# Two masked attention layers on eight cores: own rows by halves, idle matmuls at the start, the split of y by DMA, and a bank of its own for the last tile's sums

**Profiler page.** One profiled execution on the slowest core, in us unless ns is written; L12 is line 12 of the kernel. 1 busy time (PEld: TensorE's weight loads), 2 busy tenths in 40 slices (PEclk: granted clock), 3 DMA queues, 4 the chain that ended last, 5 costly groups with the idle time before them and its releaser, 6 DMA issues.

```text
span 121.2 us, 3346 instructions; the slowest of 8 cores (119.9 to 121.2 us)
## 1 busy us (share of the span) xinstructions
PE 105.9 (87%) x1018; PEld 88.9 (73%) x1018; DVE 107.2 (88%) x261; ACT 89.0 (73%) x219; POOL 40.2 (33%) x50
## 2 busy tenths in 40 slices
PE   0037999999999999899999959699999999999980
PEld 0025275397998899789999948499899867769980
DVE  0599999999999999959879997999899899999982
ACT  1229997999999989999999943799769944455000
POOL 5256642333594237920004910733003920000000
PEclk9999999999999999999999999999999999999997
DMA  2699999999999954282700000000000000000002
GB/s 50 171 268 339 303 262 284 274 334 335 322 333 357 343 197 125 97 191 68 243 5 3 0 0 0 0 5 0 0 8 0 0 5 0 0 8 0 0 5 87
DMA packets 7893, 15.22 MB, mean 126 GB/s; under 512 B 579, under 2 KB 4804, under 8 KB 6852
## 3 DMA queue, kind: packets, MB, share of 16 engines
q1 hardware_dynamic: 7440, 14.62, 39.4%
q10 hardware_dynamic: 436, 0.39, 0.9%
HBM read 14.75 MB, written 0.26 MB: 124 GB/s over the span
## 4 chain that ended last, share of the span: by engine, by line
PE 72%; DVE 9%; issue 7%; DMA 5%; ACT 3%; SPq 1%; DVEq 1%; ACTq 0%
PE O L436 15%; PE S L409 9%; PE S L411 8%; PE S L410 8%; PE O L441 7%; PE O L445 7%; PE O L443 6%; PE S L399 6%; DMA rows<-x_keys 5%; DVE squares_x L672 2%; ACT wts L552 2%; DVE rows L651 2%; PE T L336 1%; DVE wts L756 1%; PE T L366 1%
## 5 line engine op out<-in xcount | busy, mean ns | idle before, releaser
L552 ACT ACTIVATE wts<-S,key_scale 128x256 f32<-128x256 f32 (+1 forms) x104 | 45.9, 541 | 14.5 <-PE S L411 7.9
L756 DVE TENSOR_TENSOR wts<-adj,wts 128x1024 f32<-128x1024 f32 x28 | 33.6, 1219 | 2.6 <-ACT wts L559 1.5
L409 PE MATMUL S<-q_T,keys 128*128 128x256 f16 (+1 forms) x96 | 27.8, 290 | 1.8 <-ACT wts L552 1.0
L411 PE MATMUL S<-q_T,keys 128*128 128x256 f16 (+1 forms) x96 | 27.9, 290 | 0.0
L410 PE MATMUL S<-q_T,keys 128*128 128x256 f16 (+1 forms) x96 | 27.9, 290 | 0.0
L436 PE MATMUL O<-rows,wts 128*128 128x129 f32 x224 | 26.4, 275 | 0.2 <-DVE wts L756 0.2
L436 PEld LDWEIGHTS O<-rows,wts 128*128 128x128 f32 x224 | 25.7, 191 | 0.6 <-issue 0.4
L445 PE MATMUL O<-vals,wts_lo 128*128 128x129 f16 x144 | 25.2, 219 | 0.0
L443 PE MATMUL O<-vals,wts 128*128 128x128 f16 x144 | 25.2, 218 | 0.0
L441 PE MATMUL O<-vals,wts 128*128 128x129 f16 x144 | 25.2, 221 | 0.0
L930 POOL TENSOR_TENSOR roots<-moments,neg_half 128x4 f32<-128x4 f32 x16 | 17.2, 1100 | 23.3 <-DVE squares_x L672 12.5
(11 more groups left out here) (80 smaller groups left out, 133.3 us busy)
## 6 DMA issues: line engine op xcount, KB each, us to landing
adj<-adjT SPq DMA_DIRECT2D x8, 1024.0 KB, 19.4
y_rows<-y_keys SPq DMA_DIRECT2D x8, 256.0 KB, 5.3
y_T<-yT SPq DMA_DIRECT2D x8, 256.0 KB, 5.2
rows<-x_keys SPq DMA_DIRECT2D x7, 256.0 KB, 6.4
out<-x_res ACTq DMA_DIRECT2D x2, 128.0 KB, 1.8
x_res<-x_own SPq DMA_DIRECT2D x1, 128.0 KB, 3.1
x_res<-x_own ACTq DMA_DIRECT2D x1, 128.0 KB, 3.3
w_T<-WT SPq DMA_DIRECT2D x1, 64.0 KB, 2.8
```

Of the source, the lines that this page charges most:

```text
L409: nc.tensor.matmul(o, k[:, 0, :], q[:, 0, :], start=True, stop=False)
L411: last = nc.tensor.matmul(o, k[:, 1, :], q[:, 0, :], start=False, stop=True)
L552: last = nc.scalar.activation(e[:, c], S[i % 2][:, c], ACT.Exp if layer else ACT.Tanh, scale=key_scale[layer][:, t0 + j:t0 + j + 1])
L756: nc.vector.tensor_tensor(tiles(wts[i % SLOTS]), a, tiles(e), ALU.mult).then_inc(wts_ready, 1)
```

**Starting point.**

| | before |
|---|---|
| time, median of 3 (lowest to highest) | 122.83 us (122.52 to 123.8) |
| the profiled execution: its own time | 122.77 us |
| its span on the slowest core | 121.2 us |
| PE (TensorE matmul) busy | 105.9 us, 87% |
| PEld (TensorE weight load) busy | 88.9 us, 73% |
| DVE (VectorE) busy | 107.2 us, 88% |
| ACT (ScalarE) busy | 89.0 us, 73% |
| POOL (GpSimd) busy | 40.2 us, 33% |
| moved by DMA | 15.22 MB |

**Reference program.**

```python
h = max(layernorm(x), 0)                       # x: 4096 x 128, float32
A = h @ h.T / (|h| |h|.T)                      # cosines of all pairs of rows
A = exp(tanh(A * b / 8) * 8) * adj             # adj: 4096 x 4096 of zeros and ones
x = x + (A / rowsum(A)) @ h @ W.T + bias       # layer 0
h = max(layernorm(x), 0)
cos = l2norm(h) @ l2norm(y).T                  # y: 4096 x 128
P = softmax(cos where adj is 1)
x = x + 0.5 * (P @ y) + 0.5 * h                # layer 1
```

**Patch.**

- Own rows: the 512 own rows are loaded tile by tile on two queues. Statistics, centring, squares, inverse lengths, queries, transposes and copies go by halves of two tiles. The first half's squares and queries are on ScalarE, the second half's on VectorE.
- Idle matmuls: 18 matmuls of 256 columns on zeros stand at the head of TensorE's order, 12 and 6 more behind the matmul that spreads bias and b. All write into S[1].
- y: GpSimd's queue issues DMAs that read float32 and write the high half of the transposed y in float16. An engine writes the negated high half into the place of the low half (ScalarE for four groups of the transposed y, VectorE for the rest), and a second DMA of the same data with an add makes the low half. For the rows of y ScalarE's cast stays, and only the low half is made by negation and an adding DMA.
- Layer 0's group 6 is split too, as group 7 was.
- In layer 1 the sums of tiles 0 to 2 share one bank and tile 3 has the other. The last step ends with three tiles and then one, and their stores go through different queues.
- There are 6 slots of weights instead of 5, some waits are asked once for a group, and all places in the tables are new.

```diff
-SPLIT = (7,)
+SPLIT = (6, 7)
...
-SLOTS = 5
+SLOTS = 6
...
+YT_BY_DMA = (0, 1, 2, 3, 4, 5, 6, 7)
+Y_BY_DMA = (0, 1, 2, 3, 4, 5, 6, 7)
+WARM_FIRST = 18
+WARM_AGAIN = (12, 6, 0, 0)
...
-    keep_warm=[None, None, None, None],
...
+    keep_warm=[1, 2, None, None],
...
+        LAST = SUB - 1
+        sum_of = lambda layer, u: (O[:, u // LAST, u % LAST * (D + 1):(u % LAST + 1) * (D + 1)] if layer else
+                                   sums(u // HALF)[:, u % HALF, :])
+        opens_bank = lambda layer, u: u in ((0, LAST) if layer else (0, HALF))
         sums = lambda h: O[:, h, 0:HALF * (D + 1)].rearrange("p (u c) -> p u c", u=HALF)
+
+        part_of = lambda k: slice(LAST, SUB) if k else slice(0, LAST)
...
+
+            def store(k):
+                sp.wait_ge(res_ready, k + 1)
+                sp.dma_start(*stored_part(k)).then_inc(stored, 16)
+
+            for h in range(2):
+                sp.dma_start(x_res[:, h * HALF, :], x_own[h * HALF]).then_inc(own_in[h], 16)
...
+            def turn_q0(h):
+                pe.wait_ge(q0_f[h], 1)
+                for u in range(HALF):
+                    last = nc.tensor.transpose(turned_q0(h)[:, u * P:(u + 1) * P], q_f[:, h * HALF + u, :], ident[:, :])
                 last.then_inc(q0_turned, 1)
...
             def keep_warm(n):
 
                 for k in range(n):
-                    nc.tensor.matmul(O[:, 0, FREE:512], idle[:, 0:P], idle[:, 0:512 - FREE], start=True,
-                                     stop=True, skip_group_check=True)
...
+            def square_own(h):
+                act.wait_ge(x_h[0], h + 1)
+                for u in range(h * HALF, (h + 1) * HALF):
+                    last = nc.scalar.activation(squares["own"][:, u, :], rows[:, u, 0:D], ACT.Square,
+                                                accum_out=moments[:, 0, 1, u:u + 1])
+                last.then_inc(own_ss[h], 1)
+
+            def make_q0(h):
+                act.wait_ge(own_inv, h + 1)
+                for u in range(h * HALF, (h + 1) * HALF):
+                    last = nc.scalar.activation(q_f[:, u, :], rows[:, u, 0:D], ACT.Relu,
+                                                scale=roots[:, 0, 1, u:u + 1])
+                last.then_inc(q0_f[h], 1)
+
+            def copy_q0(h):
+                act.wait_ge(q0_turned, h + 1)
+                nc.scalar.activation(q32_T[:, halfq(h)], turned_q0(h), ACT.Copy, scale=UNIT).then_inc(q0_ready, 1)
+
+            def split_q0(h):
+                act.wait_ge(q0_turned, h + 1)
+                nc.scalar.activation(q_T[0][:, 0, halfq(h)], turned_q0(h), ACT.Copy, scale=UNIT).then_inc(q0_hi, 1)
 
             def split_yT(g):
                 act.wait_ge(yT_in[g], 16)
-                nc.scalar.activation(keys[1][:, 0, cols(g)], y_T[:, g % YT_SLOTS, :], ACT.Copy).then_inc(yT_hi, 1)
...
+            def negate_yT(g):
+                act.wait_ge(yT_in[g], 16)
+                nc.scalar.activation(keys[1][:, 1, cols(g)], keys[1][:, 0, cols(g)], ACT.Copy, scale=-1.0).then_inc(
+                    yT_negated[g], 1)
...
-            act.dma_start(x_res[:, GT // 2:GT, :], x_own[:, GT // 2:GT, :]).then_inc(x_in_rest, 16)
+            for h in range(2):
+                act.dma_start(x_res[:, h * HALF + 1, :], x_own[h * HALF + 1]).then_inc(own_in[h], 16)
...
+            def stats_own(h):
+
+                dve.wait_ge(own_in[h], 32)
+                nc.vector.bn_stats(mv[:, half(h), :].rearrange("p u c -> p (u c)"),
+                                   x_res[:, half(h), :].rearrange("p u d -> p d u")).then_inc(own_mv, 1)
...
+            def square_own(h):
+                dve.wait_ge(x_h[0], h + 1)
+                for u in range(h * HALF, (h + 1) * HALF):
+                    last = nc.vector.scalar_tensor_tensor(
+                        out=squares["own"][:, u, :], in0=rows[:, u, 0:D], scalar=0.0, in1=rows[:, u, 0:D],
+                        op0=ALU.max, op1=ALU.mult, accum_out=moments[:, 0, 1, u:u + 1])
+                last.then_inc(own_ss[h], 1)
...
+            def make_q0(h):
+                dve.wait_ge(own_inv, h + 1)
+                for u in range(h * HALF, (h + 1) * HALF):
+                    last = nc.vector.tensor_scalar(q_f[:, u, :], rows[:, u, 0:D], roots[:, 0, 1, u:u + 1], None,
+                                                   ALU.mult)
+                last.then_inc(q0_f[h], 1)
...
+            def negate_yT(g):
+                dve.wait_ge(yT_in[g], 16)
+                nc.vector.tensor_scalar(keys[1][:, 1, cols(g)], keys[1][:, 0, cols(g)], -1.0, None,
+                                        ALU.mult).then_inc(yT_negated[g], 1)
...
+            def negate_y(g):
+                dve.wait_ge(y_hi, g + 1)
+                nc.vector.tensor_scalar(vals[1][:, 1, group(g), 0:D], vals[1][:, 0, group(g), 0:D], -1.0, None,
+                                        ALU.mult).then_inc(y_negated, 1)
...
 
-            def finish(h):
-                dve.wait_ge(*((products_done, last_of[1, h] + 1) if h else (half_done, 1)))
-                nc.vector.reciprocal(inv_sum[:, 1, half(h)], sums(h)[:, :, D]).then_inc(out_sum, 1)
-                dve.wait_ge(out_sum, h + 1)
-                dve.wait_ge(base_ready, h + 1)
-                for u in range(HALF):
-                    v = h * HALF + u
-                    last = nc.vector.scalar_tensor_tensor(out=res[:, v, :], in0=sums(h)[:, u, 0:D],
-                                                          scalar=inv_sum[:, 1, v:v + 1], in1=base[:, v, :],
+            def finish(k):
+
+                if k == 0:
+                    dve.wait_ge(base_ready, 2)
+                    dve.wait_ge(tiles_done, 1)
+                else:
+                    dve.wait_ge(products_done, NS)
+                sums_1 = O[:, k, 0:(D + 1) * (1 if k else LAST)].rearrange("p (u c) -> p u c", c=D + 1)
+                nc.vector.reciprocal(inv_sum[:, 1, part_of(k)], sums_1[:, :, D]).then_inc(out_sum, 1)
+                dve.wait_ge(out_sum, k + 1)
+                for u in range(SUB)[part_of(k)]:
+                    last = nc.vector.scalar_tensor_tensor(out=res[:, u, :], in0=sum_of(1, u)[:, 0:D],
+                                                          scalar=inv_sum[:, 1, u:u + 1], in1=base[:, u, :],
                                                           op0=ALU.mult, op1=ALU.add)
                 last.then_inc(res_ready, 1)
 
@@ -853,16 +956,22 @@
                     mask(i)
                 for i in due(VECTOR_AT["low"], beat):
...
+            def cast_yT(g):
+                pool.dma_start(keys[1][:, 0, cols(g)], yT[g]).then_inc(yT_in[g], 16)
+
+            def add_yT(g):
+                pool.wait_ge(yT_negated[g], 1)
+                pool.dma_start(keys[1][:, 1, cols(g)], yT[g], accum_op=ALU.add).then_inc(yT_added[g], 16)
+
+            def add_y(g):
+                pool.wait_ge(y_negated, count(rows_by_dma, g))
+                pool.dma_start(vals[1][:, 1, group(g), 0:D], y_keys[g], accum_op=ALU.add).then_inc(y_added[g], 16)
 
```

More of the change, by code:

```diff
@@ L33 @@
 Y_SLOTS = 4
-WARM_FIRST = 0
-WARM_AGAIN = (0, 0, 0, 0)
+YT_BY_DMA = (0, 1, 2, 3, 4, 5, 6, 7)
+Y_BY_DMA = (0, 1, 2, 3, 4, 5, 6, 7)
+WARM_FIRST = 18
+WARM_AGAIN = (12, 6, 0, 0)
 TENSOR_AT = dict(
[L39 to L48, removed]
-    keep_warm=[None, None, None, None],
+    scores=[7, 8, 10, 11, 13, 14, 19, 22, 25, 26, 30, 31, 33, 34, 37, 39, 50, 51, 52, 53, 55, 58, 59, 61, 62,
+        64, 65, 68, 70, 72, 73, 76],
+    turn_keys=[5, 6, 9, 12, 17, 18, 23, 28],
+    spread_rows=[0],
+    turn_q0=[3, 4],
+    turn_att=[40, 48],
+    project=[42, 49],
+    turn_q1=[47, 56],
+    products=[15, 16, 20, 21, 24, 27, 29, 32, 35, 36, 38, 41, 43, 44, 45, 46, 54, 57, 60, 63, 66, 67, 69, 71,
+        74, 75, 77, 78, 79, 80, 81, 82],
+    keep_warm=[1, 2, None, None],
@@ L66 @@
[L66 to L69, removed]
+    copy_keys=[6, 7, 16, 22, 27, 29, 34, 39],
+    square_own=[0, None],
+    make_q0=[1, None],
+    copy_q0=[4, 5],
+    split_q0=[3, 8],
+    split_yT=[None, None, None, None, None, None, None, None],
+    negate_yT=[None, None, None, None, 57, 63, 71, 81],
+    split_y=[9, 10, 41, 60, 61, 62, 67, 68],
+    square_y=[2, 11, 21, 26, 58, 59, 73, 84],
+    copy_att=[52, 64],
+    copy_att_T=[54, 66],
@@ L70 @@
+    split_q1=[65, 75],
+    store=[None, 90],
 )
 VECTOR_AT = dict(
[L73 to L78, removed]
@@ L91 @@
[L91 to L102, removed]
+    mask=[32, 34, 41, 43, 47, 54, 57, 62, 63, 64, 71, 73, 74, 75, 77, 81, 102, 104, 107, 110, 111, 112, 115,
+        117, 118, 120, 124, 125, 126, 130, 131, 135],
+    low=[None, None, None, None, None, None, None, None, None, 68, 72, None, None, None, 78, 83, 103, 106, 109,
+        113, 114, 116, 119, 121, 122, 127, 128, 129, 132, 133, 134, 136],
@@ new lines @@
+    low_x=[None, None, None, None, None, None, 46, 55],
+    scale_x=[14, 29, 35, 40, 48, 53, 56, 61],
+    take_rows=[7],
+    make_q0=[None, 10],
+    low_q0=[18],
+    square_y=[None, None, None, None, None, None, None, None],
```

(114 more changed lines are left out.)

237 lines of the change are left out of this document (121 added, 116 removed).

**After the run.** New time over old: 1.0405, so slower.

The changed kernel is slower: 127.91 us (median of 4 runs, 127.43 to 128.82) against 122.89 us for the kernel before in the same runs, a ratio of 1.0405 with a 95% interval of 1.0317 to 1.0494.

What follows compares the result with a forecast made beforehand. TensorE was taken to bound the kernel once its first scores run, with VectorE and ScalarE close behind. Terms summed to 4.7 us, 1.6 us was taken back, giving 119.7 us, range 117.2 to 122.9.

Steps and rivals of the forecast that it cites:

- its strongest way to a slower result: GpSimd's adding DMAs land late, delaying layer 1's first scores and products or inverse roots: 125 us; slower by over 1%: 0.11.
- four more megabytes of reads: Size given to the adding DMAs of GpSimd's queue, read in small pieces, within the warning of a slower result.
- The start: Up to the first scores and queries: idle matmuls and work by halves were to save 3.0 us.
- half speed in the first scores: TensorE, mostly idle before, ran the first scores at half speed; idle matmuls should remove about 1.8 us.
- slow transposes: Transposes of the queries at the start: idle matmuls should remove 0.4 us.
- the wait for the queries: A 2.38 us wait at the start; halves, with ScalarE sharing squares and queries, should cut about 0.8 us.
- Work by halves: At the start, with ScalarE sharing squares and queries: about 0.8 us off the wait for the queries.
- The work: Sixteen products in group 6 as three 16-bit matmuls, 0.175 us against 0.236 in float32, save 1.0 us of TensorE.
- the stretch between the layers: TensorE's pause between the layers: VectorE trading sixteen subtractions for twelve cheaper negations helps by 0.4 us.
- the end: Behind the last matmul, one tile in place of two: perhaps 0.3 us.
- its three waits of 2 us: Waits from late adding DMAs, at layer 1's first scores and products or the inverse roots; three would end at 125 us.
- the prediction's 3.1 us: Whole forecast gain: terms of 4.7 us less 1.6 us taken back, giving 119.7 us.

**Why the prediction was wrong.**

It forecast 119.7 us and faster; the kernel took 127.91 us against 122.89 us, 4% slower.

**The main cause: a load of adj that landed late because DMAs of GpSimd's queue were in its way.** adj, the mask of zeros and ones, comes in eight loads of 1 MB on SyncE's queue. In the changed order the last of them stands behind a load of y's rows that waits for a cast of ScalarE, and it leaves at 45.4 to 47.3 us, where the kernel before had issued it by 20.8 to 21.5 us. On core 1 GpSimd issues seven DMAs that cast the transposed y from 40.2 to 47.8 us, and adding ones behind them. The load then takes 9.7 to 12.1 us to land over the eight cores; VectorE, which needs it for its mask, stands 5.6 to 8.0 us, and TensorE 2.4 to 4.8 us in its longest wait for that. On the six cores with the longer waits the mean granted clock drops to 0.960 to 0.987. With four of the casts moved behind the load, which was still issued late, it landed after 5.0 to 7.5 us and the kernel took 122.04 us: 5.9 us back by that one edit. The adding DMAs behind the casts moved with them, so their shares are not told apart. With the load alone moved ahead the kernel took 123.89 us. The kernel before, with its load issued at 44.1 to 45.2 us but with no DMAs on GpSimd's queue, had it land after 5.9 to 8.1 us and took 122.72 us, as without the edit. So it takes both, the late issue and GpSimd's DMAs. The Trainium skill, "DMA: Bandwidth & Descriptors", section "SWDGE vs HWDGE vs iDMA", says that the two kinds of queue feed different internal queues of a DMA engine, between which it goes round-robin. The trace is in line with this, though it does not show the turns themselves: 9.7 to 12.1 us to land with work issued on the other queue, 5.9 to 8.1 us without.

**The step that failed: what the DMAs of GpSimd's queue do, and where.** The prediction named them as its strongest way to a slower result, with 125 us, but as adding DMAs that would come too late for layer 1. The harm was done in layer 0, by the casting DMAs with the adding ones behind them, and it went to another queue's load. The prediction also counted them by bytes: four more megabytes of reads. The engines' time did not follow the bytes: the software queue held them for 27.3% of their span with 3.15 MB written, the hardware queue for 33.8% with 12.72 MB, over three times as long per megabyte written. Each of these DMAs reads twice what it writes, and per megabyte read it is still 1.6 times as long, an estimate from the same figures with 24 DMAs of 256 KB read. And the prediction did not follow the order of SyncE's queue, where the load of adj stood behind a wait for a late cast. That was to be read in the changed kernel, since the wait stands in its load of y and the tables give the order.

**The clock.** That TensorE would pause in layer 0, and lose its clock for it, was in no term. On core 1 the granted clock reads 0.50 from 60 to 64 us and 0.68 to 68 us, behind a wait of TensorE of 3.8 us. On core 3 that wait was 2.9 us, its clock stayed full, and its span was 121.6 us against 126.7. Not all of that gap is the pause, as core 1's clock had also read 0.58 from 12 to 16 us. The Trainium skill, "TensorE: Matmul & The Clock Gate", section "Part 1: The HAM clock gate (the "warmup" mystery)", says that the default state is throttled and that activity releases it. The trace agrees: half rate behind the pause, and 1.00 again from 68 to 72 us, after TensorE had been busy throughout from 64 to 68 us.

**The start: faster scores, but no sooner products.** The start was put at 3.0 us: half speed in the first scores, slow transposes, the wait for the queries. Half speed was real: four float32 records took 3.75 us before and eight take 3.67 us after, on core 3. The sixteen float32 records of the scores were done 2.6 us sooner by the medians of the eight cores. Work by halves was to start the scores sooner, and they began 0.5 us later (12.1 against 11.6 us). The first products came no sooner, at a median of 24.0 us in both: behind the quick scores TensorE stands 1.18 us for ScalarE, and it has six more 16-bit score matmuls to do first. With the load of adj ahead, taking the idle matmuls out gave 124.88 us against 123.89, with times that overlap (123.02 to 125.75 and 123.23 to 125.03 us), so their worth in the whole time is not shown. Going by halves was not tried alone.

**The work: about as forecast.** The three-matmul products take 29.1/160, or 0.182 us, where 0.175 was reckoned. Sixteen more of them replace sixteen float32 ones of 0.236 us, so group 6 gives 0.9 us of TensorE against the 1.0 us of the prediction, by the records. Splitting it was not tried alone. VectorE was relieved by 5.8 us; what that alone bought was not measured.

**Layer 1 and the end: the other way.** The prediction gave 0.4 us for the stretch between the layers and 0.3 us for the end. From the copy of layer 0's second half to the end the slowest core before took 50.4 us (70.78 to 121.2). The changed one took 51.2 us (75.49 to 126.7), and with both stalls out it took 51.0 us (69.08 to 120.1). One wait that can be named, on every core of the changed kernel, is ScalarE's 3.13 us for a scale of the keys from GpSimd. On GpSimd the inverse root that makes it and the small operation ahead of that took 2.98 and 2.89 us behind adding DMAs, against 2.09 and 0.42 us at most in that stage of the kernel before, on its slowest core. Here the prediction's own warning came true, that such DMAs would hold up the inverse roots, though its three waits of 2 us became one. At the end nothing was gained: from the start of the last matmul to the end of the span it is 3.6 us before (117.63 to 121.2) and 3.7 us after (122.98 to 126.7). The second finish covers one tile now, but it stands behind the first, which covers three.

**What was left of the gain.** With the load of adj moved ahead, and two negations of y moved on VectorE behind the masks of layer 0, VectorE waits for no load of adj and no cast. The kernel then took 121.78 us, 0.78% faster than before (interval 0.59 to 0.96%). So the prediction's 3.1 us was 0.9 us even with the stalls out. On the slowest core layer 0's second half was copied 1.7 us sooner than before (69.08 against 70.78 us), where start and work together were put at 4.0 us, and layer 1 gave 0.6 us of that back. What moving the work on y to DMAs is worth by itself stays open: with y cast and subtracted by the engines, in an order in which TensorE stood 7.2 us for VectorE, the kernel took 136.4 us.

**What to carry to other kernels.**

When work moves from an engine to DMAs, reckon those DMAs by the time that they hold the DMA engines, and ask which load of another queue is under way or due then. In a queue that issues in order, follow each wait and look at what stands behind it: a load that nobody needs soon can hold one that is needed next. When a DMA stall is mended, look where the wait went, as it may move to the next load. Put an instruction that waits for a DMA behind the ones that the critical path needs, and where two such faults meet, test each alone, as one may cost nothing without the other.

**What the runs showed of the hardware.**

- DMAs on one queue slow a load on another: with casting and adding DMAs under way 1 MB of adj took 9.7 to 12.1 us to land, with four of the casts moved away 5.0 to 7.5 us, and in the kernel before, issued almost as late, 5.9 to 8.1 us.
- Full DMA engines do not mean full bandwidth. With casting and adding DMAs on the way the share was 1.10 at 194 GB/s (52 to 58.5 us on core 1). In the kernel before it was 0.99 at 310 GB/s (12 to 40 us, core 3). Part of that is how it is counted: the profile counts 3.15 MB for GpSimd's queue, which is what its 24 DMAs write, and they read twice as much.
- Matmuls on zeros speed up the real ones behind them: with the load of adj ahead, the first eight float32 records took 3.67 us on all eight cores with the idle matmuls in front, and 3.90 to 5.68 us without. The granted clock read 1.00 from 12 to 16 us in both.
- They do not hold the clock for good: on core 1 of the changed kernel it still fell to 0.58 from 12 to 16 us, behind several pauses of 0.5 to 0.8 us, and eight float32 records took 5.17 us there. The other seven cores stayed at 1.00.

```profile
12.00:16.00 4.00, 4.00 (x9) 1.88 (x8) 2.99 (x11) 3.19 (x13) 2.44 (x3) 0.58 1.04 260
...
12.38 5.17 PE L446 MATMUL S<-q_T,keys 128*128 128x512 f32 x8
```

The first of these lines is core 1's busy time by stretch, the second its timeline of PE, both of the changed kernel.
